# A perceiver layer: one cross-attention group in another order, one group's self-attention queries as native float32 products, one router product earlier

### What does this kernel compute?

```python
x = x + xattn(layernorm(x), ctx, mask, Wq, Wk, Wv, Wo)   # 16 heads, 8 KV heads, head size 128
x = x + attn(layernorm(x), w_q, w_kv, w_dense)           # 16 heads, 4 KV groups, head size 128, causal
h = layernorm(x)
scores = sigmoid(h @ gate_w); selected = top_k(scores + expert_bias, 2)
comb = one_hot(selected) * scores / sum(selected scores)
x = x + (silu(h @ sg) * (h @ su)) @ sd + sum_e comb[:, e] * ((silu(h @ G[e]) * (h @ U[e])) @ D[e])
```

### What does the change do?

In the second cross-attention group TensorE does the query product of group 2 ahead of the value projection of group 0, and the output projection of group 0 between the two attends; ScalarE, VectorE and GpSimd follow with their copies and rests. In the second self-attention group the queries are native float32 products, batch 0's between the steps of the first group, and no `hi` and `lo` parts of those weights are made. In the router the product for batch 0 is issued ahead of the turns of batch 1's rows, with three warming matmuls behind it, and two instead of one behind the turns.

```diff
--- before.py
+++ after.py
@@ -366,10 +366,8 @@
 
             def load_q(r):
 
-                if r == 2:
-                    sp.wait_ge(qb_psum, 1)
-                elif r > 2:
-                    sp.wait_ge(wq2_ready, r - 2)
+                if r >= 2:
+                    sp.wait_ge(qb_psum, r - 1)
                 sp.dma_start(wq2_of[r % 2][0].rearrange("p (k e) -> p k e", k=HB), sq_v[r]).then_inc(ld_wq2[r % 2], 16)
 
             def load_kv(r):
@@ -385,7 +383,7 @@
             def load_d(r):
                 if isinstance(r, int) and r == R - 1:
 
-                    sp.wait_ge(wq2_ready, R - 2)
+                    sp.wait_ge(wq2_ready, R - 3)
                     dst, done = wq2, ld_wd2_last
                 else:
                     after(sp, wd2_ready, r)
@@ -506,9 +504,9 @@
             rest_wq(2)
             ctx_rest(1)
             rest_o(0)
-            rest_wq(3)
             for c in range(4):
                 rest_p(1, 1, c)
+            rest_wq(3)
             with pool.Fori(2, G - 2) as g:
                 beats(g, True)
             for g in range(G - 2, G):
@@ -517,7 +515,7 @@
                 rest_p(LAST - 1, 0, c)
 
             def split_q(r):
-                pool.wait_ge(wq2_hi_ready, r)
+                pool.wait_ge(wq2_hi_ready, r - 1)
                 raw, hi, lo = wq2_of[r % 2]
                 rest(lo, raw, hi, wq2_ready)
 
@@ -538,7 +536,6 @@
             power(0, 1)
             pool.wait_ge(xn_ready, B + 1)
             split_d(0)
-            split_q(1)
             power(1, 1)
             split_k(1)
             normalise(0)
@@ -850,17 +847,17 @@
             score(1, 3)
             attend_first(12, 16)
             score(1, 4)
-            y_project(0, 0)
-            score(1, 5)
             q_project(2, 0)
             q_project(2, 1)
             wk_transpose(2)
+            y_project(0, 0)
+            score(1, 5)
             score(1, 6)
-            out_project(0, 0)
             q_fold(2)
             score(1, 7)
             pe.wait_ge(ctx_lo_ready, B)
             attend(1, 1, 0)
+            out_project(0, 0)
             attend(1, 1, 1)
             with pe.Fori(2, G - 1) as g:
                 for m in range(BEATS):
@@ -928,14 +925,14 @@
                 if h == 1:
                     last.then_inc(done, 1)
 
-            def query0(head, b, done):
-
-                dst, h = (QA, QB)[head // 2], head % 2
+            def query_whole(r, head, b, done=None):
+
+                dst, h, raw = (QA, QB)[head // 2], head % 2, wq2_of[r][0]
                 for k in range(HB):
                     at = (k * HR + head) * P
-                    last = pe.matmul(dst[:, (h * B + b) * T:(h * B + b + 1) * T], wq2[:, at:at + P],
+                    last = pe.matmul(dst[:, (h * B + b) * T:(h * B + b + 1) * T], raw[:, at:at + P],
                                      xnT[:, k, b * T:(b + 1) * T], start=(k == 0), stop=(k == HB - 1))
-                if h == 1:
+                if h == 1 and done is not None:
                     last.then_inc(done, 1)
 
             def values2(b):
@@ -953,14 +950,14 @@
                 values2(b).then_inc(done, 1)
 
             def queries2(r, cols):
-                pe.wait_ge(wq2_ready, r)
-                pe.wait_ge(xnT_ready, 2 * B)
+                pe.wait_ge(wq2_ready, r - 1)
                 for head in range(HR):
                     query(r, head, cols, (qa_psum, qb_psum)[head // 2])
 
             def keys_values2(r, cols, done):
                 pe.wait_ge(wk2_ready, r)
                 pe.wait_ge(wv2_ready, r + 1)
+                pe.wait_ge(xnT_ready, 2 * B)
 
                 after(pe, v2_ready, r)
                 for k in range(HB):
@@ -1034,7 +1031,11 @@
                 if before:
                     for b in range(B):
                         attend2(r - 1, b)
-                queries2(r + 1, both)
+                if before:
+                    queries2(r + 1, both)
+                else:
+                    for head in range(HR):
+                        query_whole(1, head, 1, (qa_psum, qb_psum)[head // 2])
                 if before:
                     dense2(r - 1)
                 keys_values2(r + 1, both, kv2_psum)
@@ -1077,21 +1078,26 @@
             pe.wait_ge(ld_wq2[0], 16)
             pe.wait_ge(xnT_whole, B + 1)
             for head in range(3):
-                query0(head, 0, first_q)
+                query_whole(0, head, 0, first_q)
             vo_project(LAST)
-            query0(3, 0, first_q)
+            query_whole(0, 3, 0, first_q)
             keys_values0(0, first_kv)
+            pe.wait_ge(ld_wq2[1], 16)
+            pe.wait_ge(first_qk_ready, 1)
+            query_whole(1, 0, 0)
+            query_whole(1, 1, 0)
             pe.wait_ge(first_qk_ready, 2)
             scores2(0, 0)
-            keep_warm(bank[4], 3)
+            query_whole(1, 2, 0)
+            query_whole(1, 3, 0)
             xn_transpose(1, 1, WQK_BANK)
             keep_warm(bank[4], 2)
             pe.wait_ge(xnT_whole, B + 2)
-            query0(0, 1, qa_psum)
-            query0(1, 1, qa_psum)
+            query_whole(0, 0, 1, qa_psum)
+            query_whole(0, 1, 1, qa_psum)
             keys_values0(1, kv2_psum)
-            query0(2, 1, qb_psum)
-            query0(3, 1, qb_psum)
+            query_whole(0, 2, 1, qb_psum)
+            query_whole(0, 3, 1, qb_psum)
             group2(0, False)
             for r in range(1, R - 1):
                 group2(r, True)
@@ -1110,12 +1116,13 @@
             pe.wait_ge(ld_gate, 32)
             xn_transpose(0, 2, bank[2])
             keep_warm(QA, 2)
+            gate(0)
+            keep_warm(QA, 3)
             pe.wait_ge(xn_half, 1)
             pe.transpose(bank[5][:, 0:P], xn[:, 1, 0:P], ident[:])
             pe.wait_ge(xn_half, 2)
             pe.transpose(bank[5][:, P:2 * P], xn[:, 1, P:2 * P], ident[:]).then_inc(xnT_psum, 1)
-            gate(0)
-            keep_warm(QA, 1)
+            keep_warm(QA, 2)
             gate(1)
 
             def gate_up(i, s):
@@ -1374,10 +1381,10 @@
             copy_first(5)
             ctx_round(3)
             exp_row(0, 2)
+            q_copy(1)
+            wkT_copy(1)
             copy_first(6)
             copy_first(7)
-            q_copy(1)
-            wkT_copy(1)
             wq_round(2)
             ctx_round(NCH)
             ctx_round(NCH + 1)
@@ -1390,14 +1397,14 @@
             exp_row(1, 0)
             exp_row(1, 1)
             oT_unit(0, 0)
-            wq_round(3)
-            yT_copy(0)
-            p_round(0, 1, 0)
             q_copy(2)
             wkT_copy(2)
+            yT_copy(0)
+            wq_round(3)
+            p_round(0, 1, 0)
             p_round(0, 1, 1)
+            fold_copy(2, 0)
             exp_row(1, 2)
-            fold_copy(2, 0)
             p_round(0, 1, 2)
             p_round(0, 1, 3)
             exp_row(1, 3)
@@ -1422,8 +1429,6 @@
             act.activation(wv2, wv2_raw, ACT.Copy).then_inc(wv2_ready, 1)
             act.wait_ge(ld_wd2, 16)
             act.activation(wd2_hi, wd2, ACT.Copy).then_inc(wd2_hi_ready, 1)
-            act.wait_ge(ld_wq2[1], 16)
-            act.activation(wq2_b_hi, wq2_b, ACT.Copy).then_inc(wq2_hi_ready, 1)
 
             QA, KV, PC = bank[0], bank[2], bank[5:7]
 
@@ -1759,7 +1764,7 @@
 
             def round_q(r):
                 after(dve, qb_psum, r - 1)
-                dve.wait_ge(wq2_hi_ready, r - 1)
+                after(dve, wq2_hi_ready, r - 2)
                 dve.wait_ge(ld_wq2[r % 2], 16 * (r // 2 + 1))
                 raw, hi, _ = wq2_of[r % 2]
                 round_to(hi, raw, wq2_hi_ready)
@@ -1824,11 +1829,11 @@
             oT_rest(0, O_BANK[0], 0)
             turn(1, 1)
             mask_pair(1, 4)
-            yT_rest(0)
+            q_rest(2)
+            wkT_rest(2)
             denominators(1, 1)
             mask_pair(1, 5)
-            q_rest(2)
-            wkT_rest(2)
+            yT_rest(0)
             mask_pair(1, 6)
             fold_rest(2, 0)
             mask_pair(1, 7)
```

### What does the profiler show before the change?

The page is one execution under the profiler, slowest core; times in us unless marked ns, Lnnn a source line. Parts: engine busy times, 40 slices in busy tenths (PEclk is TensorE's granted clock), DMA queues, the critical chain, the costliest instruction groups (busy, mean ns, idle before and its releaser), DMA issues.

```text
span 342.2 us, 6811 instructions
## 1 busy us (share of the span) xinstructions
PE 329.7 (96%) x2222; PEld 299.0 (87%) x2222; DVE 270.4 (79%) x466; ACT 229.2 (67%) x410; POOL 220.2 (64%) x136
## 2 busy tenths in 40 slices
PE   6999988999999999999999999999999999899995
PEld 5887867999999999999999989899898897699995
DVE  2776888898988989889889889676558736479997
ACT  3799449586688777777777675993256666267761
POOL 3766709799499599499588786853625873117550
PEclk9999999999999999999999999999999999989999
DMA  6811558875896895885875976995052045004530
GB/s 211 244 33 38 115 134 192 218 167 132 219 211 140 205 206 124 213 200 124 200 183 115 206 176 175 204 268 178 2 164 84 0 156 153 3 0 131 178 107 32
DMA packets 32565, 49.98 MB, mean 146 GB/s; under 512 B 5536, under 2 KB 23072, under 8 KB 32544
## 3 DMA queue, kind: packets, MB, share of 16 engines
q1 hardware_dynamic: 32544, 49.72, 57.4%
HBM read 20.08 MB, written 0.26 MB: 59 GB/s over the span
## 4 chain that ended last, share of the span: by engine, by line
PE 86%; DVE 6%; ACT 4%; issue 2%; POOL 1%; DVEq 0%; POOLq 0%; ACTq 0%
PE bank L586 12%; PE bank L587 12%; PE bank L588 12%; PE pair L586 11%; PE pair L588 11%; PE pair L587 11%; PE bank L984 2%; PE bank L790 2%; PE bank L1014 1%; ACT probs L1253 1%; PE pair L977 1%; PE bank L977 1%; ACT first_pT L1334 1%; PE pair L943 1%; DVE resid L2047 1%
## 5 line engine op out<-in xcount | busy, mean ns | idle before, releaser
L455 POOL TENSOR_TENSOR pT<-pT,pT_hi 128x1024 fp32r<-128x1024 f32 x54 | 129.3, 2418 | 34.5 <-ACT pT_hi L1263 34.4
L1253 ACT ACTIVATE probs<-probs,lowest 128x2048 f32<-128x2048 f32 x32 | 64.4, 2012 | 23.3 <-DVE lowest L1650 23.3
L1263 ACT ACTIVATE pT_hi<-pT 128x1024 fp32r<-128x1024 f32 x56 | 57.7, 1055 | 12.7 <-DMA pT<-ctx_raw 11.6
L587 PE MATMUL bank<-pT,ctx_hi 128*128 128x256 f32 x224 | 64.2, 287 | 0.0
L586 PE MATMUL bank<-pT_hi,ctx_lo 128*128 128x256 f32 x224 | 63.9, 285 | 0.0
L588 PE MATMUL bank<-pT_hi,ctx_hi 128*128 128x256 f32 x224 | 63.6, 284 | 0.0
L586 PE MATMUL pair<-ctxT_hi,qk_lo 128*128 128x512 f32 x128 | 52.2, 408 | 0.0
L588 PE MATMUL pair<-ctxT_hi,qk_hi 128*128 128x512 f32 x128 | 50.1, 391 | 0.0
L587 PE MATMUL pair<-ctxT_lo,qk_hi 128*128 128x512 f32 x128 | 50.0, 391 | 0.0
L1650 DVE CUSTOM_DVE_ANT_0 probs<-pair,mask_bias,lowest 128x1024 f32<-128x1024 f32 x32 | 40.9, 1280 | 10.2 <-PE pair L588 9.5
L455 POOL TENSOR_TENSOR ctx_lo<-ctx_raw,ctx_hi 128x512 fp32r<-128x512 f32 (+1 forms) x19 | 31.4, 1666 | 23.8 <-ACT ctx_hi L1542 17.5
(11 more groups left out here) (280 smaller groups left out, 794.3 us busy)
## 6 DMA issues: line engine op xcount, KB each, us to landing
pT<-blocks SPq DMA_DIRECT2D x112, 128.0 KB, 2.3
pT<-ctx_raw SPq DMA_DIRECT2D x112, 128.0 KB, 2.3
ctx_raw<-ffn_experts_gate_up_dram SPq DMA_DIRECT2D x16, 256.0 KB, 2.9
wq<-in_L_xattn_Wq_dram SPq DMA_DIRECT2D x8, 256.0 KB, 2.7
ctx_raw<-in_ctx_dram SPq DMA_DIRECT2D x8, 256.0 KB, 6.5
wo<-in_L_xattn_Wo_dram SPq DMA_DIRECT2D x8, 256.0 KB, 3.0
blocks<-in_L_attn_w_dense_dram SPq DMA_DIRECT2D x4, 512.0 KB, 4.8
ctx_raw<-_L_ffn_experts_down_dram SPq DMA_DIRECT2D x16, 128.0 KB, 2.4
```

Of the source, the lines that this page charges most:

```text
L455: pool.tensor_tensor(dst, src, hi.bitcast(F32), ALU.subtract).then_inc(ready, 1)
L587: pe.matmul(dst, w[0], x[1], start=False, stop=False)
L1253: act.activation(probs[:, j], probs[:, j], ACT.Exp, bias=lowest[:, p, j, 1:2], scale=-1.0, accum_out=den[:, p, j:j + 1]).then_inc(exps, 1)
L1263: act.activation(hi_slot(c), chunk(p, c).bitcast(F32), ACT.Copy).then_inc(pT_hi_ready, 1)
```

### How fast was the old version?

| what | value |
|---|---|
| median of three runs | 344.44 us (343.89 to 344.46) |
| profiled execution, its own time | 343.99 us |
| span of its records | 342.2 us |
| TensorE matmul busy | 329.7 us, 96% |
| VectorE busy | 270.4 us, 79% |
| ScalarE busy | 229.2 us, 67% |
| GpSimd busy | 220.2 us, 64% |
| mean granted TensorE clock | 0.993 |
| chain that ended last, by engine | PE 86%, DVE 6%, ACT 4%, issue 2%, POOL 1% |

### Faster or slower?

About level: a run takes 0.23% less time than it did.

The changed kernel takes 343.55 us (median of 8 runs, 342.70 to 343.81), the kernel before 344.11 us (8 runs, 343.89 to 344.46). The ratio is 0.9977 with a 95% interval of 0.9968 to 0.9987: faster by about 0.2%, not by the 0.7% that was predicted. A second measurement gave 343.47 against 344.29 us, ratio 0.9983 (0.9970 to 0.9997).

A forecast was written before the change was run, and what follows sets the result against it. The prediction took TensorE to bound the kernel almost everywhere (86% of the chain that ended last), so only its waits could pay. Sum: 344.4 - 1.6 - 0.3 - 0.2 - 0.3 = 342.0 us, range 340.8 to 343.6 us.

The forecast's parts named there:

- The loop behind it has no holes, so the gain is carried to the end: Cross-attention loop after the second group: TensorE has no waits there, so the roughly 1.6 us gained before it lasts.
- The order of the second group: Second cross-attention group: group 2's query product fills a TensorE wait, output projection goes behind an attend; 1.6 us gained.
- The three waits that the forecast named: Second cross-attention group: TensorE waits 1.67 us for oT_lo, about 0.45 us before the output projection, 1.03 us for wkT_lo.
- The new wait ahead of score (1,6): Second cross-attention group: score (1,6) still needs the mask of pair (1,4), opening a new hole of about 1.6 us.
- The earlier query copy of group 1: Cross-attention: copying group 1's queries earlier should give another 0.3 us.
- The native queries: Second self-attention group: 3.6 us native instead of 2.85 us split, half moved into the first group's wait; net 0.2 us gained.
- The router: Router: the first product leaves the stretch behind the turns; holding the clock has half a chance of 0.6 us, counted 0.3 us.
- The path by which the time was to end on the other side: Strongest way to a slower end, 344.9 us: second group's holes form again in full, self-attention queries cost 0.4 us.
- The 0.4 us of the queries: Self-attention: native queries ahead of batch 1's turn delay it by about 0.4 us, passing through ScalarE's exponentials to the normalisation.
- the hole behind the late mask: Second cross-attention group, slower case: the holes form again in full behind the mask of pair (1,4), started at 48.91 us.

### Why was the prediction wrong?

The direction was right, and the time lay inside the range of 340.8 to 343.6 us by 0.05 us, but the kernel gained 0.56 us where 2.4 us were forecast (0.82 us in the second measurement). What it gained came from the new order in cross-attention: with that order as before, and the other two parts as changed, the kernel took 344.40 us against 344.37 us before.

**The main cause** of so small a gain is that the new order of the second cross-attention group, worth 1.0 to 1.2 us there, loses 0.45 to 0.9 us again in the first pass of the loop behind it. No other step of the forecast missed by more; the two next largest misses, about half a microsecond each, follow below. The change moved GpSimd's rest of group 3's query weights behind four rests of turned blocks. SyncE's next weight load waits for that rest, and the load stands in SyncE's queue ahead of the 16 moves of the next turned blocks. The load started at 62.53 us (61.44 before), the moves at 64.84 us (63.77 before); ScalarE then waited 2.04 us for them, and TensorE stood before the value projection until 80.55 us. With this one line put back, and all else changed, the loop's loss was 0.02 us in the trace. That kernel took 343.15 us, 0.9958 of the time before (0.9941 to 0.9975), against 0.9977 (0.9968 to 0.9987) with the line as changed; these intervals overlap, so it is the trace that shows the cause. ScalarE's row and SyncE's, of the kernel before:

```profile
75.62 2.01 ACT L1263 ACTIVATE pT_hi<-pT 128x1024 fp32r<-128x1024 f32 x2 [0.20 <-DMA pT<-blocks]
```

```profile
61.44 0.44 SPq L299 DMA_DIRECT2D wq<-in_L_xattn_Wq_dram  x1
...
63.77 10.04 SPq L284 DMA_DIRECT2D pT<-blocks  x16
```

The same rows of the changed kernel:

```profile
76.69 2.01 ACT L1270 ACTIVATE pT_hi<-pT 128x1024 fp32r<-128x1024 f32 x2 [2.04 <-DMA pT<-blocks]
```

```profile
62.53 0.39 SPq L299 DMA_DIRECT2D wq<-in_L_xattn_Wq_dram  x1
...
64.84 10.04 SPq L284 DMA_DIRECT2D pT<-blocks  x16
```

**"The loop behind it has no holes, so the gain is carried to the end"** is the step that failed. It is true of the kernel before, whose TensorE had no wait in the loop. But a loop without holes on one engine may still have little room on the others. In the kernel before ScalarE already waited 0.20 us for these moves (its copy at 75.62 us); with TensorE 0.8 us ahead and the moves 1.07 us later, the room was gone. The diff's moved line on GpSimd was in view and was not followed to the queue that waits for it.

**The order of the second group** was to bring 1.6 us and brought 1.13 us. (The three waits that the forecast named, 1.67, 0.45 and 1.03 us, add up to 3.15 us and not to its 3.4 us; with 1.6 us back, its gain stays near 1.6 us. Its 0.45 us was idle time of the weight loads.) The new wait ahead of score (1,6), behind the mask that starts at 49.27 us, came much as forecast: 1.27 us against 1.6. What was not counted are two shorter waits: 0.35 us of the weight loads ahead of the value projection at 47.27 us, and 0.17 us of TensorE before the last attend, at 61.17 us, for GpSimd's last rest. That rest is not late because GpSimd starts late. With the rest of the weights put back, GpSimd began its four rests at 51.20 instead of 51.61 us, idled 0.62 us before the third, for a copy that ScalarE starts at 55.48 us, and TensorE waited 0.41 us at the same place; the gain was 1.13 us again. That these two waits are the whole of the missing 0.5 us is read from the traces and was not tried by itself.

**The earlier query copy of group 1** was to bring 0.3 us; between the masks at 27.02 and 42.28 us of the kernel before, the changed kernel makes up 0.16 us (from +0.51 to +0.35).

**The native queries** were to bring 0.2 us net and cost 0.22 to 0.27 us in five executions. The delay was named rightly: the turn of batch 1's rows falls back by about 0.26 us, and the delay passes through ScalarE's exponentials to the second normalisation. Wrong was to add to that the time that TensorE saves on products: what is saved there is spent again waiting, 0.69 us, for that normalisation. With the queries split again the stage cost nothing against before. With the turn put ahead of the second two heads' queries, and the two warming matmuls behind it left out, it gained 0.30 us with the same native products.

**The router** was given half a chance of 0.6 us by the clock. The mechanism is right. Without the edit TensorE idles and the granted clock falls to 0.50, which is 1.2 GHz; with it the clock stays at 1.00, 2.4 GHz, and the stage gains 0.67 us in the trace. The order of the products alone gave nothing up to the first expert: its products start 9.79 us behind the dense product's start before (289.57 to 299.36 us) and 9.80 us with the change (289.68 to 299.48 us), and the gain comes behind that point, where the clocks differ. The clock was at 0.50 behind 0.94 us of TensorE work in the two microseconds from 296 us, and at 1.00 behind 1.99 us. The Trainium skill (TensorE: Matmul & The Clock Gate, Part 1) puts it as "the default state is throttled, and activity releases the throttle". The trace agrees.

But the fall does not happen in every execution. The profiled execution with the fall has a mean granted clock of 0.993. A mean of 0.995 or lower stood in 15 of 35 runs of the kernel before and in 9 of 21 on another occasion, and in 6 of 12 runs of the change without the router edit; with the edit in 1 of 66. That the others' low means come from the same place was not traced. If the edit is worth 0.67 us in such a run and nothing in the rest, its mean is about 0.3 us, the forecast's size; this is an estimate. The times bear it out only roughly: the runs of the kernel before with the low mean took 344.48 us in the median against 344.20 us of the other 20, and 344.65 against 344.09 us on the other occasion.

The steps of the profiled execution, against the same instructions in the kernel before, are +0.35 us at 42 us, -1.13 in the second group, +0.61 in the loop, +0.27 in self-attention and -0.67 in the router and experts. They give -0.57 us, and the last addition came 0.56 us earlier. That this is also the difference of the medians is luck. The execution was 0.51 us behind at 27 us, ahead of all that the change touches there, where a second execution of the changed kernel was 0.05 us ahead; and it lost 0.36 us again behind the last addition. With the means of the two executions' steps (0.17 us for the query copy, 1.06 for the second group, less 0.53 in the loop and 0.25 in self-attention) and 0.3 us for the router, the gain comes to about 0.75 us, an estimate; 0.56 and 0.82 us were measured.

The path by which the time was to end on the other side, at 344.9 us, had two parts. The 0.4 us of the queries came as 0.25; the hole behind the late mask took 1.27 us of the gain, and the order still paid.

With GpSimd's rest put back, the turn ahead of those queries and the two warming matmuls left out, the kernel took 342.30 us, 0.9945 of before (0.9928 to 0.9962), against 343.47 us of the changed kernel beside it: near the 342.0 us that were forecast for the change as it stands.

### What carries over to other kernels?

When a diff moves an operation later on an engine that is not the bottleneck, look up who waits for its semaphore. Here SyncE's queue, waiting at one load, held the 16 moves behind it, and the loss appeared 18 us later on TensorE. The Trainium skill (Perfetto Trace Analysis, Optimization Strategy) says to find the gaps on the engine in question and then what blocks each; the trace agrees that this works, and here the steps back from the gap at 80.55 us, through VectorE, ScalarE, the moves and SyncE's loads, led to the moved line. Work saved on an engine that waits for another's result later in the same stage is not a gain: place it so that what the other engine waits for comes first.

Compare kernels stage by stage, by the start of the same instruction in each; that showed steps of 0.2 us where the times of whole runs of one kernel differ by a microsecond and more. Where the steps add up to the measured time, look whether the start and the end of the execution were the same too.

### What did the runs show of the hardware?

The granted clock of TensorE fell to 0.50 in the traced executions of the kernel before and of the change without the router edit, after a stretch whose longest wait in the rows was 1.06 and 1.07 us. The mean clock was as low as in these (0.995 or less) in only some executions of the same program: 15 of 35. With the router's first product and three warming matmuls in that wait, and two instead of one behind the turns, it was so in 1 of 66 runs.

SyncE starts 16 DMAs of 128 KB in 10.0 us when nothing holds it, 0.63 us each, so two such sets fill 20 of the loop's 27 us per pass (the masks (4,4) and (5,4) start 27.0 us apart). A load ahead of such a set that started 1.09 us later put the set off by 1.07 us.
